# Rolled head slots, earlier loads and naming, and the second norm's mean from a matmul column

## The diff under test

The mean of the second norm becomes a further column of `v` and of `mix` (weights whose value is -1/(16 D)), and its variance is taken by two ScalarE passes (Square with accumulation) in place of bn_stats and bn_aggr on VectorE. EARLY goes from 5 to 4 (SA from 73 to 57), the first half is named at fixed steps 27 to 29 and not 31 to 32, a gather is issued three slots ahead and not two, and the slots with a late store are rolled too, for which VectorE copies row number and entry into small rings. Weights are loaded two pieces a step from step 0, the gate weights' matmuls come behind the first transposes, and the norm's sums move to another PSUM bank.

```diff
-    EARLY = 5
+    EARLY = 4
+    STORED = GROUPS - 2
-    DX = D + E
-    DV = D + 2 * E
+    EX = E + 1
+    DX = D + EX
+    DV = D + 2 * EX
+    PITCH = D + 16
+    MEAN = -1.0 / (16 * D)
...
-        norm_ps = bank_s[:, 0:NT]
+        norm_ps = bank_m[:, 512 + 320:512 + 320 + NT]
...
-        LATE_FIRST = 1
-        LATE = (GROUPS - EARLY - 1) * GT * TOP_K
+        LATE_FIRST, LATE = 4, (GROUPS - STORED) * GT * TOP_K
         NAME_B = LATE_FIRST + LATE + 2
-        HEAD = NAME_B + 3
-        E_ROLL = (HEAD, HEAD + (SLOTS - 3 - HEAD) // UNROLL * UNROLL - 1)
+        MAIN = NAME_B + 5
+        MAIN_LAST = MAIN + (SLOTS - 4 - MAIN) // UNROLL * UNROLL - 1
+        SEGMENTS = ((0, LATE_FIRST - 1, False, False), (LATE_FIRST, LATE_FIRST + 3, False, True),
+                    (LATE_FIRST + 4, LATE_FIRST + LATE - 1, True, True),
+                    (LATE_FIRST + LATE, MAIN - 1, False, False), (MAIN, MAIN_LAST, True, False),
+                    (MAIN_LAST + 1, SLOTS, False, False))
...
-                while loaded < loads and pieces_until(k + 3) >= loaded * PER_LOAD - 1:
-                    load_raw(loaded)
-                    loaded += 1
+                for n in range(loaded, min(loads, loaded + 2)):
+                    load_raw(n)
+                loaded = min(loads, loaded + 2)
...
+            def store_late(s):
+                q = s.place(4)
+                wait(pool, late_ready, (s - LATE_FIRST).value(2, 2))
+                hold(pool, held_pool)
+                pool.indirect_dma_start(table[:, :], bass.IndirectOffsetOnAxis(late_row[:, q:q + 1], 0),
+                                        late_entry[:, q], None).then_inc(late_stored, 16)
...
-                if k == LAST_STEP - 3:
+                if k == ROUTE + EARLY * GROUP + 4:
                     name_slots(SA, 0, range(EARLY))
...
+            gather(Index(2))
...
-            def expert_step(s):
-                if (s + 2).within(SLOTS):
-                    gather(s + 2)
+            def expert_step(s, late):
+                if (s + 3).within(SLOTS):
+                    gather(s + 3)
                 if (s - 1).within(SLOTS):
                     add(s - 1)
-                if s.i is None and 0 <= s.base - LATE_FIRST < LATE:
-                    g, i = divmod(s.base - LATE_FIRST, GT * TOP_K)
-                    store_entry(EARLY + 1 + g, i)
+                if late:
+                    store_late(s)
...
+            def variance2(b):
+                wait(act, x1_ready, NT * (b + 1))
+                wait(act, var_ready, b + 2)
+                for t in range(NT):
+                    wait(act, var2_ready, NT * b + t)
+                    act.activation(squares[:, :], x1[:, b % 2, t, 0:D], ACT.Square, bias=x1[:, b % 2, t, D + E:DX],
+                                   scale=1.0 / 16, accum_out=means[:, (b + 3) % 2, NT + t, 1:2]) \
+                        .then_inc(var2_ready, 1)
...
             for k in range(LAST_STEP + 1):
-                if is_batch(k - 4):
-                    normalize2(k - 4)
+                if is_batch(k - 3):
+                    variance2(k - 3)
...
+                if is_batch(k - 4):
+                    normalize2(k - 4)
...
-            def stats2(k, t):
-                b = k - 3
-                wait(dve, x1_ready, NT * (b + 1))
-                dve.bn_stats(part2[:, t, :], x1[:, b % 2, t, 0:D]).then_inc(part2_ready, 1)
...
-                if k == LAST_STEP - 2:
+                if k == ROUTE + EARLY * GROUP + 6:
                     name_tokens(0, first_slots, SA)
-                    for s in range(3):
+                    for s in range(4):
                         gather_no(Index(s))
...
+            def late_no(s):
+                i = s - LATE_FIRST
+                dve.tensor_copy(late_row[:, s.place(4):s.place(4) + 1], row_flat[:, bass.ds(i.value(), 1)]) \
+                    .then_inc(late_ready, 1)
+                dve.tensor_copy(late_entry[:, s.place(4)], entry_flat[:, bass.ds(i.value(2), 2)]) \
+                    .then_inc(late_ready, 1)
...
-                if (s + 3).within(SLOTS):
-                    gather_no(s + 3)
+                if (s + 4).within(SLOTS):
+                    gather_no(s + 4)
```

More of the change, by code:

```diff
@@ L51, in is_step, with slot_steps @@
         return self.i is None and self.base == n
[L54 to L62, removed]
+def slot_steps(eng, segments, body):
+    for first, last, rolled, late in segments:
+        if rolled:
+            with eng.Fori(0, (last - first + 1) // UNROLL) as i:
+                for u in range(UNROLL):
+                    body(Index(first + u, i, UNROLL), late)
+        else:
+            for k in range(first, last + 1):
+                body(Index(k), late)
 def wait(eng, sem, count):
@@ L229, in graph_and_experts @@
         first_free, start_row = kept(E), kept(E)
-        entry = kept(2 * TOP_K * GT * 2).rearrange("p (q k t c) -> p q k t c", q=2, k=TOP_K, c=2)
-        row_u = kept(2 * TOP_K * GT, U32).rearrange("p (q k t) -> p q k t", q=2, k=TOP_K)
+        entry_flat = kept(2 * TOP_K * GT * 2)
+        entry = entry_flat.rearrange("p (q k t c) -> p q k t c", q=2, k=TOP_K, c=2)
+        row_flat = kept(2 * TOP_K * GT, U32)
+        row_u = row_flat.rearrange("p (q k t) -> p q k t", q=2, k=TOP_K)
+        spare = Area(by_slot_at + SLOTS // 8 * 8 * 4 + ALIGN, 3 * ALIGN)
+        late_entry, late_row = spare("late_entry", [P, 4, 2]), spare("late_row", [P, 4], U32)
+        assert spare.at <= by_slot_at + P * 2 * 4
         pad_id, slot_no = kept(1), kept(2)
@@ L243, in graph_and_experts @@
         XR = 5
-        x_in = small("x_in", [P, XR, NT, DX])
+        x_in = small("x_in", [P, XR, NT, PITCH])
         g_lo = small("g_lo", [P, DC, NODES], F32R)
@@ L255, in graph_and_experts @@
         g_hi = large("g_hi", [P, DC, NODES], F32R)
-        x1 = large("x1", [P, 2, NT, DX])
+        x1 = large("x1", [P, 2, NT, PITCH])
         xn2 = large("xn2", [P, 2, NT, D])
@@ L259, in graph_and_experts @@
         part1 = packed(NT * 6).rearrange("p (t n) -> p t n", t=NT)
-        part2 = packed(NT * 6).rearrange("p (t n) -> p t n", t=NT)
+        squares = packed(D, BF16)
         means = packed(2 * 2 * NT * 2).rearrange("p (q t n) -> p q t n", q=2, n=2)
@@ L280, in graph_and_experts @@
         wg_sb = area("wg_sb", [P, DC, E])
-        wgc_sb = area("wgc_sb", [P, DC, E])
+        wgc_sb = area("wgc_sb", [P, DC, EX])
+        mean_col = area("mean_col", [P, 1])
         row_sum = area("row_sum", [P, 3, DC])
@@ L327, in graph_and_experts @@
         part1_ready = sem("part1_ready")
-        part2_ready = sem("part2_ready")
         mean_ready = sem("mean_ready")
+        var2_ready = sem("var2_ready")
         var_ready = sem("var_ready")
@@ L366, in graph_and_experts @@
         id_ready = sem("id_ready")
-        entries_stored = sems("entries_stored", GROUPS)
+        entries_stored = sems("entries_stored", STORED)
+        late_ready = sem("late_ready")
+        late_stored = sem("late_stored")
         plan = sem("plan")
@@ L450, in graph_and_experts @@
         ROUTE = GROUP + 3
-        LATE_FIRST = 1
-        LATE = (GROUPS - EARLY - 1) * GT * TOP_K
+        LATE_FIRST, LATE = 4, (GROUPS - STORED) * GT * TOP_K
         NAME_B = LATE_FIRST + LATE + 2
-        HEAD = NAME_B + 3
-        E_ROLL = (HEAD, HEAD + (SLOTS - 3 - HEAD) // UNROLL * UNROLL - 1)
-        assert NAME_B + 6 < SA
+        MAIN = NAME_B + 5
[4 more added lines that the diff above has]
+                    (MAIN_LAST + 1, SLOTS, False, False))
+        assert LATE % UNROLL == 0 and MAIN + 3 < SA and MAIN_LAST + 4 < SLOTS
         def expert_steps(eng, body):
-            steps(eng, 0, SLOTS, *E_ROLL, UNROLL, body)
+            slot_steps(eng, SEGMENTS, body)
         block = ctx.enter_context(nc.Block())
@@ L551, in _ @@
             pool.memset(neg_part[:, :], -1.0 / D).then_inc(ident_made, 1)
+            pool.memset(mean_col[:, :], MEAN).then_inc(ident_made, 1)
             pool.memset(half[:, :], -0.5).then_inc(iotas_made, 1)
@@ L572, in store_entry @@
                 tile, kk = i // TOP_K, i % TOP_K
-                if i == 0:
+                if i % 4 == 0:
                     pool.wait_ge(id_ready, g + 1)
@@ L578, in store_entry @@
                         pool.wait_ge(blank_stored, 16)
-                hold(pool, held_pool)
+                    hold(pool, held_pool)
                 pool.indirect_dma_start(
@@ L589, in name_slots @@
                     pool.wait_ge(entries_stored[g], 16 * TOP_K * GT)
+                if half_no:
+                    pool.wait_ge(late_stored, 16 * LATE)
                 hold(pool, held_pool)
@@ L599, in gather @@
                 wait(pool, xgt_done, (s - 1).value())
-                rows = EARLY_BATCHES * NODES if s.i is None and s.base <= NAME_B else TOKENS + P
+                rows = EARLY_BATCHES * NODES if s.base < MAIN else TOKENS + P
                 hold(pool, held_pool)
@@ L614, in add, with powers, store_group @@
```

(152 more changed lines are left out.)

## The program it belongs to

```python
# x: (32, 256, 256) f32, adj: (256, 256), 8 experts, top 2, hidden 512
def gnn(s, adj, Wq, Wk, Wv):                 # s = layernorm(x)
    q, k, v = s @ Wq.T, s @ Wk.T, s @ Wv.T
    rel = adj.T[None] * (q @ k.transpose(0, 2, 1))
    rel = rel / norm(rel, axis=2, keepdims=True)
    return rel @ v

def ffn(xt, Wg, bg, W1, W3, W2):             # xt = layernorm(x), 8192 tokens
    top_vals, top_idx = top_k(xt @ Wg + bg, 2)
    gate_w = scatter(softmax(top_vals), top_idx)
    return sum(gate_w[:, e, None] * ((silu(xt @ W1[e]) * (xt @ W3[e])) @ W2[e]) for e in range(8))

x = x + gnn(layernorm(x))
x = x + ffn(layernorm(x))
```

## The kernel as it stood

| | before |
|---|---|
| median of 3 runs | 991.59 us |
| the profiled execution: time, span | 992.36 us, 990.6 us |
| TensorE busy | 914.3 us (92%) |
| VectorE busy | 492.8 us (50%) |
| ScalarE busy | 435.8 us (44%) |
| GpSimd busy | 538.4 us (54%) |
| in a graph step: the second norm's statistics on VectorE | 0.74 us (2 bn_stats) and 0.25 us (2 bn_aggr) |
| in a graph step: the normalization of x1 on ScalarE | 1.09 us (2 passes) |
| chain that ended last: TensorE, DMA, issue, GpSimd | 53%, 8%, 5%, 3% |

### Profiler output for the unedited kernel

How to read it: one execution, slowest core, us unless ns; L and a number is a source line. 1 busy time by engine, 2 the same in 40 slices (tenths; PEclk the granted TensorE clock), 3 DMA queues, 4 the chain that set the end, 5 groups by cost and what they waited for, 6 DMA issues and landing times.

```text
span 990.6 us, 21001 instructions
## 1 busy us (share of the span) xinstructions
PE 914.3 (92%) x5826; PEld 810.2 (82%) x5827; DVE 492.8 (50%) x1507; ACT 435.8 (44%) x975; POOL 538.4 (54%) x455
## 2 busy tenths in 40 slices
PE   6999999998639989998999999999999999999994
PEld 6999898887627777777788888888888888888884
DVE  4898888888563433333333433344333343334431
ACT  3667565665353333333334344343344334334332
POOL 2215677676645656666555555555555555555552
PEclk9999999999779999999999999999999999999998
DMA  5455879784452444444433333333333333333332
GB/s 171 128 172 127 148 143 143 148 151 99 106 107 34 48 49 44 49 49 45 53 51 59 53 53 53 53 53 53 55 58 56 51 55 53 53 53 54 55 56 27
DMA packets 67160, 76.01 MB, mean 77 GB/s; under 512 B 11293, under 2 KB 58526, under 8 KB 67104
## 3 DMA queue, kind: packets, MB, share of 16 engines
q0 software_dynamic: 30480, 35.69, 25.3%
q1 hardware_dynamic: 36624, 39.61, 18.3%
HBM read 39.87 MB, written 35.40 MB: 76 GB/s over the span
## 4 chain that ended last, share of the span: by engine, by line
PE 53%; DMA 8%; issue 5%; POOL 3%; ACT 1%; DVE 0%; POOLq 0%
PE bank_r L1262 17%; PE bank_x L1262 14%; PE bank_g L1262 14%; DMA xg<-tokens,kept 7%; PE bank_v L1405 5%; PE bank_v L1388 3%; POOL table L580 2%; DMA out<-y,kept 1%; POOL out L612 1%; ACT y L800 1%; POOL xg L602 0%; POOL by_slot L591 0%; ACT L702 0%; DVE w_lo L835 0%; POOLq L75 0%
## 5 line engine op out<-in xcount | busy, mean ns | idle before, releaser
L612 POOL DMA_INDIRECT out<-y,kept x135 | 214.9, 1592 | 269.0 <-ACT y L800 169.3
L1225 DVE TENSOR_TENSOR ht_lo<-bank_v,ht_hi 128x512 fp32r<-128x512 f32 x135 | 93.3, 691 | 220.8 <-ACT ht_hi L772 220.8
L1229 DVE TENSOR_TENSOR h<-bank_g,h 128x512 f32<-128x512 f32 x135 | 93.3, 691 | 181.8 <-PE bank_g L1262 181.3
L1262 PE MATMUL bank_r<-w_hi,ht_hi 128*128 x540 | 164.6, 305 | 12.7 <-issue 5.7
L602 POOL DMA_INDIRECT xg<-tokens,kept x135 | 133.6, 990 | 43.1 <-issue 38.0
L1262 PE MATMUL bank_r<-w_hi,ht_lo 128*128 x540 | 153.2, 284 | 0.0
L1262 PE MATMUL bank_r<-w_lo,ht_hi 128*128 x540 | 153.2, 284 | 0.0
L580 POOL DMA_INDIRECT table<-kept,kept x128 | 127.4, 996 | 38.8 <-issue 37.3
L800 ACT ACTIVATE y<-bank_r,kept 128x256 f32<-128x256 f32 x135 | 64.0, 474 | 178.8 <-DMA out<-y,kept 98.5
L776 ACT ACTIVATE h<-bank_x 128x512 f32<-128x512 f32 x135 | 80.7, 598 | 95.4 <-PE bank_x L1262 95.4
L1262 PEld LDWEIGHTS bank_r<-w_hi,ht_hi 128*128 128x128 f32 x540 | 103.4, 191 | 18.2 <-issue 18.0
(11 more groups left out here) (161 smaller groups left out, 1868.5 us busy)
## 6 DMA issues: line engine op xcount, KB each, us to landing
x_in<-in_x SPq DMA_DIRECT2D x32, 256.0 KB, 6.6
up_raw<-in_w SPq DMA_DIRECT2D x16, 512.0 KB, 6.9
out<-x SPq DMA_DIRECT2D x32, 256.0 KB, 6.7
tokens<-xn SPq DMA_DIRECT2D x32, 256.0 KB
w_raw<-in_w SPq DMA_DIRECT2D x8, 512.0 KB, 7.4
xg<-tokens,kept POOLq DMA_INDIRECT x135, 2.8
out<-y,kept POOLq DMA_INDIRECT x135
table<-kept,kept POOLq DMA_INDIRECT x128, 6.1
```

The source lines that it names most:

```text
L612: pool.indirect_dma_start(out[:, :], bass.IndirectOffsetOnAxis(scatter_id[:, s.place(4):s.place(4) + 1], 0), y[:, q, :], None, compute_op= ...
L1225: dve.tensor_tensor(ht_lo[:, :, :], ht_ps, ht_hi[:, :, :], ALU.subtract).then_inc(htlo_ready, 1)
L1229: dve.tensor_tensor(h[:, :], up3_ps[:, :], h[:, :], ALU.mult).then_inc(h_ready, 1)
L1262: mm = pe.matmul(out_ps, left[a], right[b], start=(first_k and i == 0), stop=(last_k and i == 2))
```

## On the chip

The kernel now needs 4.8% less time.

The changed kernel takes 944.15 us (median of 4 runs, 943.61 to 946.03), beside 992.68 us for the kernel before in the same job; the ratio is 0.9522, with a 95% interval of 0.9488 to 0.9556. The profiled execution took 943.61 us, its span is 941.9 us.

A forecast was written before the change was run, and what follows sets the result against it. TensorE was taken to bound the kernel nearly everywhere, except at the switch and in the head slots. Gains of 13 + 4 + 18 + 3 + 2 = 40 us gave 951.6 us, predicted as 951, 8 times in 10 between 932 and 972.

The forecast's parts named there:

- The main step: Head slots with a table store: gather issued too late, landing 4 to 5 us on; issued a slot earlier it's off the path.
- the switch from graph to experts: Between graph and expert stages: 13 of 16.5 us of waits for xg and by_slot gone, 4 us more from the clock.
- A slot with a store: Head, some 33 slots: from 5.66 to about 5.1 us each, GpSimd nearly full and rolled body adding register work; 18 us.
- The graph steps: Graph stage: VectorE loses about 1.0 us of each 7.4, ScalarE gains about 0.9, TensorE limits; 0 to 5 us, say 3.
- The start: Kernel start: without the wait for the gate weights, 2 us gained.
- The way to a slower kernel: Late slots costing GpSimd 6.4 us each (21 us), ScalarE conversions delayed in 32 graph steps (16 us): about 1012 us; slower 0.05.

## Afterwards

### Why the prediction was right, and where its terms were off

I forecast 951 us (932 to 972) and a faster kernel at 0.92; it took 944.15 us. The main step held: the slots with a store were slow because the gather was issued too late, and a third slot of lead removed that. The sizes of three terms were off, and the step for the switch from graph to experts was wrong. That the sum came so near is partly luck: 10 us too much stood against 18 us too little.

- **The main cause, shown by two runs.** The kernel before with nothing changed but gathers three slots ahead took 966.02 us, ratio 0.9686 (0.9626 to 0.9745), and the changed kernel with the gathers two slots ahead again took 977.26 us, ratio 0.9811 (0.9767 to 0.9855), beside 0.9522 for the change whole. So the third slot of lead is the main cause of the gain, worth about 30 of the 48.5 us.
- **How it works.** With a store in each slot, a gather landed 3.5 to 5.1 us after GpSimd had issued it. GpSimd issues add, store and gather in a fixed order, and the add needs a finished result `y`. So there is a circle, which these lines of the kernel before show (start, us, instruction, idle before it):

```profile
420.08 0.47 ACT L800 ACTIVATE y<-bank_r,kept 128x256 f32<-128x256 f32 x1 [1.54 <-PE bank_r L1262]
...
421.45 1.62 POOL L612 DMA_INDIRECT out<-y,kept  x1 [1.14 <-ACT y L800]
...
423.38 0.97 POOL L580 DMA_INDIRECT table<-kept,kept  x1 [0.30 <-issue]
...
424.66 0.99 POOL L602 DMA_INDIRECT xg<-tokens,kept  x1 [0.30 <-issue]
...
429.73 0.44 PE L1388 MATMUL bank_v<-ident,xg 128*128 128x128 f32 x2 [0.77 <-DMA xg<-tokens,kept]
...
432.11 0.47 ACT L800 ACTIVATE y<-bank_r,kept 128x256 f32<-128x256 f32 x1 [1.53 <-PE bank_r L1262]
```

Here `y` is the down product of a slot, scaled and ready to be added. GpSimd was idle until it was done; then came its add, its store and, at 424.66 us, the gather. TensorE wanted that block at 428.96 us, waited 0.77 us for it, and the `y` two slots on started at 432.11 us. From `y` to `y` that is 12.0 us for two slots, 6.0 us a slot; the mean of all 32 is 5.71 us. A gather issued three slots ahead gives the same circle three slots of time, as an estimate 12.0 / 3 = 4.0 us a slot, less than the 4.85 us of TensorE. Such waits came in about every second slot. They sum to some 12 us of the 27.4 us that these slots lost; much of the rest is TensorE's start behind a late block: the first down product came 0.6 to 0.9 us behind the transposes in 19 of the 32 slots, and in the changed kernel 0.14 us behind them in 31 of 32. There a gather goes out 7.8 us ahead of its transposes in the first rolled slots (301.23 to 309.02 us) and 5.8 us in later ones (385.61 to 391.41 us), and no transpose waits.
- **How long a gather took.** The measured median from issue to landing is 2.8 us over the whole kernel before and 4.0 us in the slots with a store. The Trainium skill, "DMA: Bandwidth & Descriptors", section "Anatomy of one DMA", has about 2.0 us fixed plus the bytes at 436 GB/s; for a gather of 128 KB that is, as an estimate, 2.3 us. The measurement decides: by 2.3 us the circle would close, as an estimate, in (12.0 - 5.1 + 2.3) / 2 = 4.6 us a slot, and a lead of two would have been enough. The cure is what the Trainium skill, "DMA: Bandwidth & Descriptors", section "Rules for kernel authors", asks for: "Issue the DMA early, do compute, wait on its semaphore late"; the traces agree: TensorE's products waited 11.2 us for gathers in the slots of the changed kernel with a lead of two, and not at all with three.
- **A slot with a store, forecast at 5.1 us: mis-sized.** It measured 4.85 us, as fast as one without. I had added about 0.3 us because GpSimd is nearly full and a rolled body has register work. The minimum for GpSimd that I had summed, 4.76 us, was near and still too long, as it held 0.59 us of idle time: in the rolled body the three issues followed each other in 4.59 us, so the register work cost nothing that shows. So this term gave 27.4 and not 18 us. Written out slot by slot the changed kernel took 948.08 us with 4.88 us a slot, so the rolling itself gave at most 4 us.
- **The switch from graph to experts, forecast at 17 us: wrong in its step.** I took 13 of the 16.5 us of waiting for `by_slot` (the table read that names the slots) and for the first gathers as gone, and 4 us of clock with them. The wait for `by_slot` (6.53 us) did go, and with it the slow matmuls behind it (0.43 us each where 0.29 us is usual; TensorE had stood idle for 6.5 us, and its granted clock was 0.50 from 260 to 264 us): the last graph step is 8.8 us shorter. What took this wait away is that the table is used two steps behind its read and not one: with five groups named early again, four steps later, it stayed away, though the kernel took 952.24 us (ratio 0.9589, 0.9533 to 0.9645). The wait for the gather didn't lie alone on the path. When it shrank from 9.98 to 4.19 and 2.12 us, the wait for the last split of the down weights grew from 5.33 to 10.08 us, and the stretch from the last `rel` (VectorE's product in a graph step) to the first down product of the experts went from 29.65 to 31.60 us. That split now waited for something else: ScalarE's copy of the weights started only at 272.61 us, when a store of normalized rows had landed that was issued at 258.70 us. The switch gave 6.8 us in all. In the six other traces that stretch is between 28.8 and 34.5 us, whatever the gathers did.
- **The graph steps, forecast at 3 us: mis-sized.** The 30 steps got 11.6 us shorter. I had taken TensorE as the limit with few gaps, but it was busy for 56.7 of 60 us there, and is now for 59.1. With the second norm's statistics back on VectorE the steps took 6.0 us more (225.20 against 219.17 us), most of them by 0.1 to 0.4 us each. The rest lies mainly in three long steps of the kernel before (10.58, 8.72 and 9.37 us), which took 7.61, 7.37 and 7.62 us even with the statistics on VectorE. With the weight loads spread out again two steps were longer, by 2.3 us in sum; what else took the long steps away wasn't isolated. They also vary: the kernel before with only the lead changed had the same graph stage and took 227.37 and not 230.78 us for it. Neither the run with the statistics nor that with the loads is distinguishable from the changed kernel by its ratio alone (0.9551 and 0.9506, against 0.9522).
- **The start, forecast at 2 us**, gave 1.4 us: TensorE's 6.8 us of waiting for the gate weights went, and 6.1 us for another weight (`wq_sb`) came.
- The sum was 40 us against 48.5 measured: 10 us too much for the switch, 9 too little for the slots and 9 too little for the graph steps.
- The way to a slower kernel that I had named, rolled late slots of 6.4 us and a later ScalarE, didn't come: the slots took 4.85 us, and though ScalarE was busy for 48.5 of 60 us (60 to 120 us), TensorE had no wait on it in the graph steps.

### What to carry to other kernels

Where a load's landing time is near the time between its issue and its use, follow the circle from one result through the issues to the next result, and divide it by the slots of lead: GpSimd, busy for 25 of 40 us, set the pace by the order of its issues, and the cure was a line that issues one slot earlier. And before a wait is booked as a gain, look for the next wait in the same stretch: in the switch, most of 10 us of waiting for a gather went and nothing was gained, as the split of the weights then waited for a store that landed later still.

### What was unexpected of the hardware

- A gather of 128 KB lands in 2.8 us (median over the kernel before) but in 4.0 us (3.5 to 5.1) where a store of 128 short rows goes out in each slot as well; the DMA engines are then busy for 0.43 and not 0.32 of the time.
- GpSimd's three indirect DMAs can be issued every 4.59 us (0.99, 1.62 and 0.98 us with gaps of 0.30 to 0.40), also in a rolled loop with waits on register values.
- In the switch, a store of normalized rows that was issued at 258.70 us landed only at 272.61 us, 13.9 us on, with three weight loads of 512 KB issued from 256.46 us on; the median of such stores is 6.5 us. In all five traces of the changed kernel and its variants with a lead of three, ScalarE waited 3.3 to 6.5 us for such a store there. No run moves these loads, so that they are the cause is not shown.
